# Rank-one term inside the products, normalisation on ScalarE, joined statistics, maxima by quarters, and every second pair by rows in a graph-plus-experts kernel

## The chip, the cores and the metric

The kernel runs on one core of a Trainium2 chip. The metric is the time of one execution in device microseconds (us); the figure for a kernel is the median of its runs. Engines are named as in the profile: PE is TensorE's matmul side and PEld its weight load, DVE is VectorE, ACT is ScalarE, POOL is GpSimd and SP is SyncE, which here only issues transfers.

## The reference

With N = 8192 nodes of 128 features and a dense 8192 x 8192 matrix `adj`, four steps follow one another, each on a layer norm of the rows:

```python
# step 1: graph layer
nbr  = adj @ n;  edge = einsum('ij,ji->i', adj, adj)[:, None]
x = x + concatenate((n, nbr, edge), 1) @ W0 + bias0
# step 2: 8 experts, top 2 of a softmax over router logits, gelu
x = x + (n1 + moe0(n1))
# step 3: normalised graph layer, d = rsqrt(rowsum(adj) + 1)
x = x + d * ((adj + I) @ (d * (n2 @ W1))) + bias1
# step 4: 8 experts, top 2 of gate logits, relu
x = x + moe1(n3)
...
```

`adj` (268 MB) is read twice, once for step 1 and once for step 3. Both `adj @ n` and the diagonal of `adj @ adj`, called the edge sum here, come out of the first pass.

## The kernel before

The program is a row of blocks; all engines meet at the end of each.

**Setup and pass 1** (lines 283 to 684). x is loaded, its row statistics are taken (`bn_stats`, `bn_aggr`, then an inverse root by integer start and three Newton steps in `rsqrt_steps`), and g0 holds the normalised rows. Its last column is set to 1, so that the product with `adj` also gives row sums; w_self and w_nbr have their last row subtracted for that. The matrix is cut into 16 x 16 tiles of 512 x 512 (1 MiB). A unit (i, j) with i < j reads tile "b" and its mirror "a", a diagonal unit only "b": 120 pair units and 16 diagonal ones, in eight groups of two rows of tiles. For a unit, PE multiplies tile "a" with g0 in plain fp32 (`plain`, line 654) and tile "b" as a sum of three products of rounded parts (`split`, lines 645 to 648). ACT rounds "b" to `hi` (line 484), DVE subtracts for `lo` (line 583). For the edge sum DVE multiplies "a" elementwise with the other tile in its layout (`products`, line 575) into `prod`, and POOL adds the four products of a pair to `accP` (line 548); `prod` has two halves, so DVE waits for POOL's adds of two units earlier. The other tile's layout comes from PE, which turns "b" in four banks `PT` (`turn`, line 618), or, for pairs with `pairs % 3 == 1`, from a third tile "r" loaded from a second copy of the matrix laid out by rows, which ACT copies to `PT` (`copy_rows`, line 494). Tiles pass through a ring of six slots; SP issues the next load when the tile six places back is used up.

**Between the passes** (lines 717 to 922). The rows are in 16 panels of 4 blocks of 128. *Accumulation:* DVE reduces the edge sums (line 779); PE turns g0 panel by panel (line 879), ACT copies the turned panel (line 743), PE forms the two products with w_nbr and w_self (lines 891, 892); DVE adds x and bias from `bt` (line 787), adds w_edge times the edge sum to each block (line 794) and takes `bn_stats` (line 799). *Statistics:* 64 `bn_aggr` (line 805) and the inverse root. *Normalisation loop:* DVE writes the normalised panel `nb` (line 817), PE turns it (line 904), ACT rounds it to n1H (line 752), DVE subtracts for n1L (line 824), PE forms the router's logits in banks 6 and 7 (lines 914, 915), POOL adds `nb` to xn. *Gates:* once all logits are there, DVE joins their two parts, takes 64 `max` (line 840) and 64 `max_index` (line 843), then the softmax and the combine weights.

**Then** come the first experts, a block before pass 2 that again has 64 `bn_aggr` (line 1186), and pass 2 with the second experts inside it, which ends the kernel.

Of the kernel before, what the change touches and what calls it, by code (L numbers as in the profile page):

```python
# [19 lines left out]
F32 = mybir.dt.float32  # L20
# [4 lines left out]
ALU = mybir.AluOpType  # L25
# [69 lines left out]

def program(nc, x, adj_tiles, adj_rows, w_gnn0, bias_gnn0, router_t, w1_0, b1_0, w2_0, b2_0,
# [18 lines left out]
    with ExitStack() as keep:  # L115
# [40 lines left out]
        w_edge = sbu("w_edge", [P, P])  # L156
# [33 lines left out]
        with ExitStack() as st:  # L190
# [4 lines left out]
            with ExitStack() as stz:  # L195
                sbz = maker(stz)
                accT_place = sbz("accT_place", [P, N])
                sbv = sbz
                stats2 = sbv("stats2", [P, BLOCKS, 6])
                bt = sbv("bt", [P, 4, W])  # L200
                nb = sbv("nb", [P, 4, W])
                lg = sbv("lg", [P, BLOCKS, E])
                mx = sbv("mx", [P, BLOCKS, E])
                ix = sbv("ix", [P, BLOCKS, E], U32)
                pr = sbv("pr", [P, BLOCKS, E])
                cw = sbv("cw", [P, BLOCKS, E])
                cwT = sbv("cwT", [P, W])
                sums_by_block = sbv("sums_by_block", [BLOCKS, P])
                nTa = sbv("nTa", [P, 2, W])
# [67 lines left out]
        g0_done = sem("g0_done")  # L277

# [8 lines left out]
        def setup_scalar(act, first_split):  # L287
            loads = [(w_self, w_gnn0[0:P, :]), (w_last_self, w_gnn0[P - 1, :].partition_broadcast(P)), (w_nbr, w_gnn0[P:2 * P, :]),
                     (w_last, w_gnn0[2 * P - 1, :].partition_broadcast(P)),
                     (w_edge, w_gnn0[2 * P, :].partition_broadcast(P)),  # L290
# [32 lines left out]
        def setup_vector(v):  # L323
# [7 lines left out]
            ch.sync()  # L331
            for b in range(BLOCKS):
                ch.mark(nc.vector.bn_aggr(mv[:, b, :], stats[:, b, :]))
            ch.sync()
            ch.mark(nc.vector.tensor_scalar(vpe[:], mv[:, :, 1], EPS, None, ALU.add))
# [15 lines left out]
            v.wait_ge(small_in, 16 * 16)  # L351
            ch.mark(nc.vector.tensor_tensor(w_self[:], w_self[:], w_last_self[:], ALU.subtract))
# [45 lines left out]
        for u in units:  # L398
            u.turns, u.reads = turns, reads
            u.tile_b = len(tiles)  # L400
            tiles.append((u, "b"))
            if not u.diag and pairs % 3 == 1:
                u.tile_r = len(tiles)
                tiles.append((u, "r"))
                reads += BPP
            else:
                turns += BPP
            if not u.diag:
                u.tile_a = len(tiles)
                tiles.append((u, "a"))  # L410
                u.pair = pairs
                pairs += 1
# [32 lines left out]
        with nc.Block() as block:  # L445
            @block.sync
            def _(sp):
                setup_sync(sp)
                for t, (u, side) in enumerate(tiles):
# [15 lines left out]
                    sp.dma_start(slot(t), src).then_inc(raw_in[t % RING1], 16)  # L465

# [228 lines left out]
        x1_summed = sem("x1_summed")  # L695
        n1_ready = sem("n1_ready")
# [14 lines left out]
        LAG = 2  # L711

# [4 lines left out]
        with nc.Block() as block:  # L717
# [20 lines left out]
            def _(act):  # L738
# [11 lines left out]
                for p in range(PANELS):  # L750
                    act.wait_ge(n1_turned, p + 1)
                    nc.scalar.activation(n1H[:, p * W:(p + 1) * W], bank[2 + p % 4][:], ACT.Copy).then_inc(n1H_done, 1)
# [23 lines left out]
            def _(v):  # L776
# [4 lines left out]
                ch.mark(nc.vector.tensor_tensor(e_sum[:], e_sum[:], e_cols[:], ALU.add))  # L781
                for p in range(PANELS + 1):
# [5 lines left out]
                    if p >= 1:  # L788
                        q = p - 1
                        v.wait_ge(x1_summed, q + 1)  # L790
                        if q == 0:
                            ch.sync()
                        for b in range(q * BPP, (q + 1) * BPP):
                            ch.mark(nc.vector.scalar_tensor_tensor(out=xn[:, b, :], in0=w_edge[:],
                                                                   scalar=e_sum[:, b:b + 1], in1=xn[:, b, :],
                                                                   op0=ALU.mult, op1=ALU.add))
                        ch.sync()
                        for b in range(q * BPP, (q + 1) * BPP):
                            ch.mark(nc.vector.bn_stats(stats2[:, b, :], xn[:, b, :]))
# [4 lines left out]
                for b in range(BLOCKS):  # L804
                    ch.mark(nc.vector.bn_aggr(mv[:, b, :], stats2[:, b, :]))
                ch.sync()
                ch.mark(nc.vector.tensor_scalar(vpe[:], mv[:, :, 1], EPS, None, ALU.add))
                rsqrt_steps(nc, ch, vpe[:], rstd[:], tmp[:])
                ch.sync()
                for p in range(PANELS + LAG):  # L810
                    if p < PANELS:
                        if p >= 4:
                            v.wait_ge(n1_turned, p - 3)
                            v.wait_ge(xn_done, p - 3)
                        for b in range(BPP):
                            blk = p * BPP + b
                            ins = nc.vector.tensor_scalar(nb[:, p % 4, b * P:(b + 1) * P], xn[:, blk, :],
                                                          mv[:, blk, 0:1], rstd[:, blk:blk + 1],
                                                          ALU.subtract, ALU.mult)
                        ins.then_inc(n1_ready, 1)  # L820
                    if p >= LAG:
                        q = p - LAG
                        v.wait_ge(n1H_done, q + 1)
                        nc.vector.tensor_tensor(n1L[:, q * W:(q + 1) * W], bank[2 + q % 4][:],
                                                n1H[:, q * W:(q + 1) * W].bitcast(F32), ALU.subtract
                                                ).then_inc(n1L_done, 1)
# [4 lines left out]
                v.wait_ge(logits_done, PANELS)  # L831
                for half in range(2):
                    blocks = lg[:, half * BLOCKS // 2:(half + 1) * BLOCKS // 2, :]
                    parts = bank[6 + half][:].rearrange("p (b s e) -> p b s e", s=2, e=E)
                    ch.mark(nc.vector.tensor_copy(blocks, parts[:, :, 0, :]))
                    ch.sync()
                    ch.mark(nc.vector.tensor_tensor(blocks, blocks, parts[:, :, 1, :], ALU.add))
                ch.sync()
                for b in range(BLOCKS):
                    ch.mark(nc.vector.max(mx[:, b, :], lg[:, b, :]))  # L840
                ch.sync()
                for b in range(BLOCKS):
                    ch.mark(nc.vector.max_index(ix[:, b, :], mx[:, b, :], lg[:, b, :]))
# [29 lines left out]
            def _(pe):  # L873
                for p in range(PANELS + 1):
# [23 lines left out]
                for p in range(PANELS + LAG):  # L898
# [8 lines left out]
                    if p >= LAG:  # L907
                        q = p - LAG
                        pe.wait_ge(n1L_done, q + 1)
                        for blk in range(q * BPP, (q + 1) * BPP):  # L910
                            cols = slice(blk * P, (blk + 1) * P)
                            at = blk % (BLOCKS // 2) * 2 * E
                            dst = bank[6 + blk // (BLOCKS // 2)]
# [218 lines left out]
        with nc.Block() as block:  # L1132
# [49 lines left out]
            def _(v):  # L1182
                ch = Chain(v, dve, dve_count[0])
                v.wait_ge(stats3_done, PANELS)
                for b in range(BLOCKS):
                    ch.mark(nc.vector.bn_aggr(mv[:, b, :], stats3[:, b, :]))
                ch.sync()
                ch.mark(nc.vector.tensor_scalar(vpe[:], mv[:, :, 1], EPS, None, ALU.add))
# [464 lines left out]
```

## Time and profile before

| | |
|---|---|
| median of 3 runs | 2630.0 us (2628.25 to 2635.35) |
| the profiled execution's own time | 2632.9 us |
| its span, first to last instruction | 2631.1 us, mean granted clock 0.968 |
| busy in the span | PE 2435.8, DVE 2369.9, ACT 1353.0, POOL 903.8 us |

A row of a timeline gives the start, the duration, the engine, the line and the operation of an instruction or of a run of equal ones (x8), and in square brackets the idle time ahead of it and what ended that. Runs of equal instructions on DVE and ACT overlap a little, so the distance from start to start is the price of one in a row. A plain fp32 matmul shows as two instructions. PEclk is TensorE's granted clock as a share of 2.4 GHz.

### The profile page before, as it was taken

What the parts mean: (1) busy time and instruction counts of PE and PEld (TensorE: products, weight loads), DVE (VectorE), ACT (ScalarE), POOL (GpSimd) and SP (SyncE); (2) the same over time, 40 slices, a digit from 0 to 9 for tenths busy, and PEclk for the clock granted to TensorE, in tenths of its full rate; (3) what the DMA queues carried; (4) which work ended last, traced back from release to release, by engine and by line L of the source; (5) the groups of instructions that cost most, each with busy time, mean ns of one, the idle gap of its engine ahead of it and who ended that gap; (6) DMA issues with size and microseconds to landing.
All of it is one profiled execution on the core that took longest, in us unless ns stands there. A gap on an engine that the chain in (4) does not pass through costs nothing. (4 is left out here: it accounts for less than half of the span.)

```text
span 2631.1 us, 36574 instructions
## 1 busy us (share of the span) xinstructions
PE 2435.8 (93%) x10845; PEld 1840.3 (70%) x10845; DVE 2369.9 (90%) x4684; ACT 1353.0 (51%) x1746; POOL 903.8 (34%) x559
## 2 busy tenths in 40 slices
PE   2999999999999999659994799999999999999998
PEld 2666766766676777557763677777777778777775
DVE  7888989999898998978889899999999999999997
ACT  3333433433333442138884666656666666666653
POOL 1999799797878775310005100000000000000000
PEclk9999999999999999659997899999999999999999
DMA  6888888888888783126552797777777777777751
GB/s 231 334 333 333 313 334 335 304 335 302 333 308 333 292 307 132 42 57 162 160 155 90 292 349 273 271 270 257 267 286 273 263 262 281 272 267 284 270 210 61
DMA packets 208757, 673.23 MB, mean 256 GB/s; under 512 B 15377, under 2 KB 118881, under 8 KB 137953
## 3 DMA queue, kind: packets, MB, share of 16 engines
q1 hardware_dynamic: 204482, 669.90, 70.6%
q10 hardware_dynamic: 4128, 1.61, 0.3%
q8 instruction: 63, 1.03, 0.1%
q14 instruction: 84, 0.69, 0.1%
HBM read 662.51 MB, written 8.95 MB: 255 GB/s over the span
## 5 line engine op out<-in xcount | busy, mean ns | idle before, releaser
L548 POOL TENSOR_TENSOR accP<-accP,prod 128x512 f32<-128x512 f32 x450 | 763.9, 1698 | 72.2 <-DVE e_rows L575 12.3
L1338 ACT ACTIVATE hi<-raw 128x1024 fp32r<-128x1024 f32 x512 | 538.4, 1059 | 322.8 <-PE bank L1545 312.4
L1386 DVE TENSOR_TENSOR lo<-raw,hi 128x1024 fp32r<-128x1024 f32 x512 | 607.7, 1218 | 64.7 <-ACT hi L1338 54.6
L484 ACT ACTIVATE hi<-raw 128x1024 fp32r<-128x1024 f32 x272 | 287.6, 1060 | 549.0 <-PE bank L648 534.7
L583 DVE TENSOR_TENSOR lo<-raw,hi 128x1024 fp32r<-128x1024 f32 x272 | 510.8, 1917 | 0.2 <-ACT hi L484 0.2
L654 PE MATMUL bank<-raw,g 128*128 128x512 f32 x960 | 433.1, 594 | 0.0
L575 DVE CUSTOM_DVE_ANT_0 prod<-bank,raw 128x512 f32<-128x512 f32 x544 | 343.5, 684 | 90.3 <-PE bank L618 84.7
L1543 PE MATMUL bank<-hi,gH 128*128 128x512 f32 x1024 | 401.0, 392 | 11.1 <-DVE lo L1386 11.0
L1544 PE MATMUL bank<-lo,gH 128*128 128x512 f32 x1024 | 399.7, 390 | 0.0
L1545 PE MATMUL bank<-hi,gL 128*128 128x512 f32 x1024 | 399.6, 390 | 0.0
L654 PEld LDWEIGHTS bank<-raw,g 128*128 128x128 f32 x960 | 177.0, 191 | 176.1 <-issue 173.0
L645 PE MATMUL bank<-hi,iwH 128*128 128x512 f32 x544 | 263.2, 484 | 18.8 <-POOL iwL L532 18.8
L1543 PEld LDWEIGHTS bank<-hi,gH 128*128 128x128 f32 x1024 | 192.8, 188 | 53.6 <-DVE lo L1386 12.7
L1545 PEld LDWEIGHTS bank<-hi,gL 128*128 128x128 f32 x1024 | 192.8, 188 | 41.1
L1544 PEld LDWEIGHTS bank<-lo,gH 128*128 128x128 f32 x1024 | 192.8, 188 | 40.7
L618 PE MATMUL bank<-ident,raw 128*128 128x128 f32 x1536 | 190.7, 279 | 28.2 <-DMA raw<-adj_tiles 28.2
L648 PE MATMUL bank<-hi,iwL 128*128 128x512 f32 x544 | 214.1, 394 | 0.0
L647 PE MATMUL bank<-lo,iwH 128*128 128x512 f32 x544 | 212.8, 391 | 0.0
L618 PEld LDWEIGHTS bank<-ident,raw 128*128 128x128 f32 x1536 | 179.7, 144 | 39.8 <-issue 28.2
L1393 DVE SCALAR_TENSOR_TENSOR h<-bank,b1s,cb 128x512 f32<-128x512 f32 x256 | 190.4, 744 | 4.3 <-PE bank L1554 2.5
L1400 DVE SCALAR_TENSOR_TENSOR hL<-h,hH 128x512 fp32r<-128x512 f32 x256 | 175.0, 684 | 6.7 <-ACT hH L1344 6.7
L1344 ACT ACTIVATE hH<-h 128x512 fp32r<-128x512 f32 x256 | 157.7, 617 | 28.1 <-PE bank L1567 25.3
(210 smaller groups left out, 3437.8 us busy)
## 6 DMA issues: line engine op xcount, KB each, us to landing
raw<-adj_tiles SPq DMA_DIRECT2D x512, 1024.0 KB, 5.3
cb<-c_dram SPq DMA_DIRECT2D x256, 256.0 KB, 5.5
raw<-adj_rows SPq DMA_DIRECT2D x40, 1024.0 KB, 7.0
bt<-x SPq DMA_DIRECT2D x16, 256.0 KB, 2.8
xb_dram<-xn SPq DMA_DIRECT2D x16, 256.0 KB, 2.3
nb<-xb_dram SPq DMA_DIRECT2D x16, 256.0 KB, 5.3
out<-oT SPq DMA_DIRECT2D x16, 256.0 KB, 2.5
stage<-w ACTq DMA_DIRECT2D x2, 512.0 KB, 15.8
```

The source lines that it names most:

```text
L484: nc.scalar.activation(hi[:, unit % HS, :], slot(u.tile_b)[:, h * HALF:(h + 1) * HALF], ACT.Copy).then_inc(hi_done, 1)
L548: nc.gpsimd.tensor_tensor(acc, old, prod[:, u.n % 2, m * W:(m + 1) * W], ALU.add).then_inc(acc_step, 1)
L575: nc.vector.tensor_tensor_reduce(prod[:, u.n % 2, m * W:(m + 1) * W], PT[m][:], slot(t)[:, m * W:(m + 1) * W], 1.0, 0.0, ALU.mult, ALU.add ...
L583: nc.vector.tensor_tensor(lo[:, unit % HS, :], slot(u.tile_b)[:, h * HALF:(h + 1) * HALF], hi[:, unit % HS, :].bitcast(F32), ALU.subtract) ...
L618: last = nc.tensor.transpose(PT[m][:, b * P:(b + 1) * P], slot(u.tile_b)[:, b * W + m * P:b * W + (m + 1) * P], ident[:])
L645: nc.tensor.matmul(dst[:], wh, hi[:, unit % HS, cols], start=begins and h == 0 and b == 0, stop=False)
L654: last = nc.tensor.matmul(OI[u.ii][:], g0[:, u.j * BPP + b, :], slot(u.tile_a)[:, b * W:(b + 1) * W], start=False, stop=end)
L1338: nc.scalar.activation(hi3[:, (2 * t + h) % 4, :], raw3[:, t % RING3, h * HALF:(h + 1) * HALF], ACT.Copy).then_inc(hi3_done, 1)
L1386: nc.vector.tensor_tensor(lo3[:, slot, :], raw3[:, t % RING3, h * HALF:(h + 1) * HALF], hi3[:, slot, :].bitcast(F32), ALU.subtract).then_i ...
L1543: nc.tensor.matmul(OG[odd][:], gH[:, blk], hi3[:, unit, cols], start=first, stop=False)
L1544: nc.tensor.matmul(OG[odd][:], gH[:, blk], lo3[:, unit, cols], start=False, stop=False)
L1545: last = nc.tensor.matmul(OG[odd][:], gL[:, blk], hi3[:, unit, cols], start=False, stop=end)
```

## The change

- *Pairs by rows:* `pairs % 2 == 1` takes the place of `pairs % 3 == 1`: 60 pairs instead of 40 load tile "r" and are copied by ACT instead of being turned by PE.
- *Rank-one term:* w_edge is no longer a tile. A small transfer at the end of pass 1's list on SP puts this row of the weights into the last row of w_self, and DVE writes the edge sums to g0's last column. PE's existing products then contain the term. PE waits at the start of the block for both.
- *Statistics:* `moments`, seven DVE instructions over all 64 blocks that join the two halves that `bn_stats` leaves, takes the place of 64 `bn_aggr` and one addition, at all three places.
- *Normalisation:* ACT writes `nb` with a scale and a bias per row (`shift1`, one more DVE instruction), interleaved with its n1H copies.
- *Maxima:* logits go to four banks (`LGB`), and DVE takes the maxima of a quarter after the n1L of panels 5, 9, 13 and 15. The Newton step of dinv moves ahead of the loop.

```diff
-            if not u.diag and pairs % 3 == 1:
+            if not u.diag and pairs % 2 == 1:
...
+                sp.wait_ge(w_self_rest, 1)
+                sp.dma_start(w_self[P - 1:P, :], w_gnn0[2 * P, :].rearrange("(o d) -> o d", o=1)
+                             ).then_inc(w_edge_in, 16)
...
+def moments(nc, ch, stats, mean, v, t):
+    ch.sync()
+    ch.mark(nc.vector.tensor_tensor(t, stats[:, :, 1], stats[:, :, 4], ALU.subtract))
+    ch.mark(nc.vector.tensor_tensor(v, stats[:, :, 2], stats[:, :, 5], ALU.add))
+    ch.mark(nc.vector.tensor_tensor(mean, stats[:, :, 1], stats[:, :, 4], ALU.add))
+    ch.sync()
+    ch.mark(nc.vector.tensor_tensor(t, t, t, ALU.mult))
+    ch.mark(nc.vector.tensor_scalar(v, v, 1.0 / P, EPS, ALU.mult, ALU.add))
+    ch.mark(nc.vector.tensor_scalar(mean, mean, 0.5, None, ALU.mult))
+    ch.sync()
+    ch.mark(nc.vector.scalar_tensor_tensor(out=v, in0=t, scalar=0.25, in1=v, op0=ALU.mult, op1=ALU.add))
...
-                ch.mark(nc.vector.tensor_tensor(e_sum[:], e_sum[:], e_cols[:], ALU.add))
+                nc.vector.tensor_tensor(g0[:, :, P - 1:P], e_sum[:].unsqueeze(2), e_cols[:].unsqueeze(2), ALU.add
+                                        ).then_inc(e_placed, 1)
...
-                for b in range(BLOCKS):
-                    ch.mark(nc.vector.bn_aggr(mv[:, b, :], stats2[:, b, :]))
-                ch.sync()
-                ch.mark(nc.vector.tensor_scalar(vpe[:], mv[:, :, 1], EPS, None, ALU.add))
+                moments(nc, ch, stats2, mv[:, :, 0], vpe[:], tmp[:])
...
+                act.wait_ge(shift1_ready, 1)
+                for p in range(PANELS + 1):
+                    if p < PANELS:
+                        if p >= 4:
+                            act.wait_ge(n1_turned, p - 3)
+                            act.wait_ge(xn_done, p - 3)
+                        for b in range(BPP):
+                            blk = p * BPP + b
+                            ins = nc.scalar.activation(nb[:, p % 4, b * P:(b + 1) * P], xn[:, blk, :], ACT.Identity,
+                                                       bias=shift1[:, blk:blk + 1], scale=rstd[:, blk:blk + 1])
+                        ins.then_inc(n1_ready, 1)
+                    if p >= 1:
+                        q = p - 1
+                        act.wait_ge(n1_turned, q + 1)
...
+                for q in range(PANELS):
+                    v.wait_ge(n1H_done, q + 1)
...
+                    if q % 4 == 1 and q > 4:
+                        maxima(q // 4 - 1)
+                maxima(3)
...
+                pe.wait_ge(e_placed, 1)
+                pe.wait_ge(w_edge_in, 16)
```

How the order moves on the engines is shown at three places. First SP in pass 1, the loads of tiles, before and now:

```order
L465 DMA raw<-adj_tiles 128x2048 x5
L465 DMA raw<-adj_rows 128x2048
L465 DMA raw<-adj_tiles 128x2048 x6
L465 DMA raw<-adj_rows 128x2048
L465 DMA raw<-adj_tiles 128x2048 x6
```

```order
L477 DMA raw<-adj_tiles 128x2048 x5
L477 DMA raw<-adj_rows 128x2048
L477 DMA raw<-adj_tiles 128x2048 x4
L477 DMA raw<-adj_rows 128x2048
L477 DMA raw<-adj_tiles 128x2048 x4
```

A tile by rows now follows after four other tiles instead of six, that is in every second pair.

Second DVE at the start of the block between the passes, before and now (`xn<-bank,bt` adds a panel to x and bias, `g` is g0):

```order
L779 TENSOR_REDUCE e_sum<-e_rows 128x64
L781 TENSOR_TENSOR e_sum<-e_sum,e_cols 128x64
L787 TENSOR_TENSOR xn<-bank,bt 128x512 x2
L794 SCALAR_TENSOR_TENSOR xn<-w_edge,e_sum,xn 128x128 x4
L799 BN_STATS stats<-xn 128x6 x4
```

```order
L809 TENSOR_REDUCE e_sum<-e_rows 128x64
L811 TENSOR_TENSOR g<-e_sum,e_cols 128x64
L818 TENSOR_TENSOR xn<-bank,bt 128x512 x2
L823 BN_STATS stats<-xn 128x6 x4
L818 TENSOR_TENSOR xn<-bank,bt 128x512
```

The four multiply-adds of a panel are gone from DVE, and the edge sums go to g0, which PE turns first.

Third DVE from the last panels of the normalisation loop to the gates, before, and the first quarter of the maxima now:

```order
L817 TENSOR_SCALAR nb<-xn,mv,rstd 128x128 x4
L824 TENSOR_TENSOR n1L<-bank,n1H 128x512 x3
L828 RECIPROCAL dinv<-dinv 128x64
...
L835 COPY lg<-bank 128x256
L837 TENSOR_TENSOR lg<-lg,bank 128x256
L835 COPY lg<-bank 128x256
L837 TENSOR_TENSOR lg<-lg,bank 128x256
L840 MAX mx<-lg 128x8 x64
L843 MAX_INDEX ix<-mx,lg 128x8 x64
```

```order
L854 TENSOR_TENSOR n1L<-bank,n1H 128x512 x6
L842 COPY lg<-bank 128x128
L844 TENSOR_TENSOR lg<-lg,bank 128x128
L847 MAX mx<-lg 128x8 x16
L850 MAX_INDEX ix<-mx,lg 128x8 x16
L854 TENSOR_TENSOR n1L<-bank,n1H 128x512 x4
```

A quarter of the maxima now stands between two stretches of n1L, and `nb` is off DVE.

## Rows read from the trace of the kernel before

**Rows 1.** Windows by stage: length; busy time per engine (instructions); PEclk, DMA share, GB/s.

```profile
50.70:1027.50 976.80, 975.53 (x4232) 670.49 (x4232) 881.50 (x1431) 384.65 (x450) 807.55 (x480) 0.99 0.83 312
1027.50:1086.50 59.00, 40.65 (x321) 37.78 (x321) 55.23 (x148) 12.62 (x19) 24.98 (x18) 0.93 0.30 91
1094.70:1138.00 43.30, 40.41 (x192) 39.52 (x192) 36.89 (x85) 10.84 (x17) 20.37 (x16) 0.50 0.00 1
```

**Rows 2.** Waits in pass 1, DVE's: us in total, times, longest.

```profile
DVE prod L575 <- PE bank L618: 84.7, 75, 2.1
DVE prod L575 <- POOL accP L548: 5.0, 3, 2.6
```

**Rows 3.** Timeline of PE in pass 1: plain products of three pairs.

```profile
307.50 3.60 PE L654 MATMUL bank<-raw,g 128*128 128x512 f32 x8
...
315.42 3.60 PE L654 MATMUL bank<-raw,g 128*128 128x512 f32 x8
321.62 3.59 PE L654 MATMUL bank<-raw,g 128*128 128x512 f32 x8
```

**Rows 4.** Timeline of DVE and POOL in the same stretch.

```profile
314.45 0.69 DVE L575 CUSTOM_DVE_ANT_0 prod<-bank,raw 128x512 f32<-128x512 f32 x1 [1.14 <-PE bank L618]
...
321.15 0.68 DVE L575 CUSTOM_DVE_ANT_0 prod<-bank,raw 128x512 f32<-128x512 f32 x1
...
328.57 0.69 DVE L575 CUSTOM_DVE_ANT_0 prod<-bank,raw 128x512 f32<-128x512 f32 x1
...
315.23 15.85 POOL L548 TENSOR_TENSOR accP<-accP,prod 128x512 f32<-128x512 f32 x9 [0.76 <-DVE e_rows L575]
```

**Rows 5.** Window of 4 us in pass 1 (columns as in rows 1).

```profile
347.00:351.00 4.00, 4.00 (x24) 3.37 (x23) 2.54 (x2) 2.03 (x2) 3.71 (x3) 1.00 1.00 412
```

**Rows 6.** Timeline of the accumulation: its start on DVE and PE, its end on DVE.

```profile
1028.13 1.93 DVE L779 TENSOR_REDUCE e_sum<-e_rows 128x64 f32<-128x1024 f32 x1 [0.34 <-PEq L445]
...
1028.12 1.06 PE L879 MATMUL bank<-ident,g 128*128 128x128 f32 x8 [0.87 <-PEq L445]
...
1031.32 0.60 PE L879 MATMUL bank<-ident,g 128*128 128x128 f32 x4
1033.54 0.60 PE L879 MATMUL bank<-ident,g 128*128 128x128 f32 x4
...
1086.49 0.22 DVE L803 TENSOR_SCALAR rowsum<-bank 128x64 f32<-128x64 f32 x1
```

**Rows 7.** Groups of instructions: busy us, mean ns of one; idle before and its releaser.

```profile
L799 DVE BATCH_NORM_STATS2 stats<-xn 128x6 f32<-128x128 f32 x64 | 14.0, 281 | 0.5
...
L787 DVE TENSOR_TENSOR xn<-bank,bt 128x512 f32<-128x512 f32 x16 | 10.8, 675 | 2.8 <-POOL bt L763 1.9 <-PE bank L892 0.9
...
L752 ACT ACTIVATE n1H<-bank 128x512 fp32r<-128x512 f32 x16 | 9.6, 597 | 37.1 <-PE bank L904 37.1
```

**Rows 8.** Timeline from the accumulation's end to the normalisation, DVE and POOL.

```profile
1070.09 5.89 DVE L794 SCALAR_TENSOR_TENSOR xn<-w_edge,e_sum,xn 128x128 f32<-128x128 f32 x4
...
1073.19 2.38 POOL L767 TENSOR_TENSOR w2L<-stage,w2H 128x1024 fp32r<-128x1024 f32 x1
...
1086.64 4.30 DVE L805 BATCH_NORM_AGGREGATE mv<-stats 128x2 f32<-128x6 f32 x64
...
1091.20 0.19 DVE L72 TENSOR_SCALAR tmp<-vpe 128x64 int32<-128x64 int32 x1
...
1094.68 5.07 DVE L817 TENSOR_SCALAR nb<-xn,mv,rstd 128x128 f32<-128x128 f32 x12
```

**Rows 9.** Timeline of ACT in setup: it normalises 28 blocks.

```profile
36.47 10.88 ACT L303 ACTIVATE g<-accT,shift,rstd 128x128 f32<-128x128 f32 x28 [3.84 <-DVE shift L338]
```

**Rows 10.** Timeline of DVE over the gates' maxima.

```profile
1138.02 0.42 DVE L835 COPY lg<-bank 128x256 f32<-128x256 f32 x1 [2.12 <-PE bank L915]
...
1139.72 4.44 DVE L840 MAX8 mx<-lg 128x8 f32<-128x8 f32 x64
...
1152.89 0.67 DVE L844 TENSOR_TENSOR pr<-lg,mx 128x512 f32<-128x512 f32 x1
```

More of the change, by code:

```diff
@@ L207, in program @@
                 cwT = sbv("cwT", [P, W])
+                shift1 = sbv("shift1", [P, BLOCKS])
                 sums_by_block = sbv("sums_by_block", [BLOCKS, P])
@@ L277, in program @@
         g0_done = sem("g0_done")
+        w_self_rest = sem("w_self_rest")
+        w_edge_in = sem("w_edge_in")
+        e_placed = sem("e_placed")
         SHARE = 36
@@ L749, in _ @@
                 nc.scalar.activation(dinv[:], rowsum[:], ACT.Sqrt).then_inc(root_done, 1)
-                for p in range(PANELS):
-                    act.wait_ge(n1_turned, p + 1)
-                    nc.scalar.activation(n1H[:, p * W:(p + 1) * W], bank[2 + p % 4][:], ACT.Copy).then_inc(n1H_done, 1)
+                act.wait_ge(shift1_ready, 1)
[12 more added lines that the diff above has]
+                        act.wait_ge(n1_turned, q + 1)
+                        nc.scalar.activation(n1H[:, q * W:(q + 1) * W], bank[2 + q % 4][:], ACT.Copy
+                                             ).then_inc(n1H_done, 1)
                 act.wait_ge(shifted, 1)
@@ L790, in _ @@
                         v.wait_ge(x1_summed, q + 1)
[L791 to L797, printed above, removed]
                         for b in range(q * BPP, (q + 1) * BPP):
@@ L803, in _ @@
                 nc.vector.tensor_scalar(rowsum[:], bank[7][:, 0:BLOCKS], 1.0, None, ALU.add).then_inc(root_in, 1)
-                for b in range(BLOCKS):
-                    ch.mark(nc.vector.bn_aggr(mv[:, b, :], stats2[:, b, :]))
-                ch.sync()
-                ch.mark(nc.vector.tensor_scalar(vpe[:], mv[:, :, 1], EPS, None, ALU.add))
+                moments(nc, ch, stats2, mv[:, :, 0], vpe[:], tmp[:])
                 rsqrt_steps(nc, ch, vpe[:], rstd[:], tmp[:])
                 ch.sync()
[L810 to L826, printed above, removed]
+                nc.vector.scalar_tensor_tensor(out=shift1[:], in0=mv[:, :, 0], scalar=-1.0, in1=rstd[:],
+                                               op0=ALU.mult, op1=ALU.mult).then_inc(shift1_ready, 1)
                 v.wait_ge(root_done, 1)
@@ L1184, in _ @@
                 v.wait_ge(stats3_done, PANELS)
[L1185 to L1188, printed above, removed]
+                moments(nc, ch, stats3, mv[:, :, 0], vpe[:], tmp[:])
                 rsqrt_steps(nc, ch, vpe[:], rstd[:], tmp[:])
```

41 lines of the change are left out of this document (21 added, 20 removed).

## Prediction

> **What bounds the kernel now.** I read the busy time by stage first, then the waits and the timeline inside the stages that the change touches. In pass 1 PE works for 975.5 of 976.8 us at a granted clock of 0.99, its upper level [rows 1]: PE is the bound there, and whatever leaves PE shortens the pass until something else is as late. Between the passes nothing is full for long: the accumulation has DVE busy for 55.2 of 59.0 us [rows 1], so DVE sets its pace; the normalisation loop has PE busy for 40.4 of 43.3 us at a granted clock of 0.50, the lower level [rows 1]; the maxima are DVE alone, after the last logits [rows 10]. The sum is made against the profiled execution's own 2632.9 us, which is 2.9 above the median of 2630.0; I take that off at the end.
>
> **Pairs by rows.** From one plain product to the next PE needs 315.42 - 307.50 = 7.92 us when the next pair is turned, and 321.62 - 315.42 = 6.20 when it comes by rows [rows 3]: the turn is worth 1.72. Twenty pairs change sides: 20 x 1.72 = 34.4 us off PE. Three things could be late next.
>
> *DVE* needs 321.15 - 314.45 = 6.70 us for one pair and 328.57 - 321.15 = 7.42 for the next, which also adds a finished panel: 14.12 for two [rows 4]. PE will need 7.92 + 6.20 = 14.12 for two. So DVE's idle time at the turns, 84.7 us in 75 waits [rows 2], disappears, but PE needn't wait: DVE's `lo` of a pair is ready one stage ahead of its use.
>
> *POOL* does nine adds in 15.85 us, 1.76 each, so 7.0 a pair; with the pause of 0.76 ahead of them counted it is 7.4 [rows 4]. A pair will come every 7.06 us. At 7.3 POOL would fall behind by 0.24 us a pair, 6.7 us over the longest group (29 pairs, 28 steps). It has room: four of the nine adds begun at 315.23 end near 322.3, and the product that needs that half of `prod` starts at 328.57 [rows 4], 6.2 us later; the diagonal units between groups, which have no adds, let it catch up. DVE waited for POOL three times, 5.0 us in all [rows 2].
>
> *The transfers.* Two pairs will need five tiles of 1.0486 MB in 14.12 us: 371 GB/s. Three pairs now need seven, 7.34 MB in 7.92 + 7.92 + 6.20 = 22.04 us: 333 GB/s. With all 16 engines busy a stretch moved 412 GB/s [rows 5]; the pass's mean of 312 at a share of 0.83 [rows 1] gives 376 at a full share. So the five tiles fit, at 90 to 99%. The ring still holds 6 / 2.5 pairs, 17 us. SP's order has only the small w_self transfer added, behind the last tile, and PE asks for it a block later: nothing. ACT's 80 more copies lie beside PE: ACT is busy for 385 of 977 us [rows 1].
>
> For these three I take 1.4 us off: **33 us** gained. Bounds: 35 at best; at worst, if POOL's 7.3 a pair became the pace from the start, (22.04 / 3 - 7.3) x 120 = 5.
>
> The Trainium skill, "DMA: Bandwidth & Descriptors", Specifications, puts what one core gets from HBM at about 358 GB/s. By that figure two pairs would take 14.65 us and this term would be 3 us. The stretch at 412 GB/s [rows 5] is over it, but for 4 us alone; that 371 holds over a whole pass no row shows.
>
> **Accumulation.** DVE loses the four multiply-adds of a panel, and PE becomes the pace: its turns of two panels stand 1033.54 - 1031.32 = 2.22 us apart where nothing holds it up [rows 6]. The new wait: PE's first turn stands behind DVE's reduction, which ends at 1030.06 [rows 6], and the write to g0 (under 0.3), so it starts at 1030.4 instead of 1028.12; all of PE's block queues behind it. Then: turns of two panels and the first products 3.2 us (1028.12 to 1031.32), fourteen periods of 2.22 are 31.1, the last products 1.8: 1066.5. DVE's add and statistics of the last panel, 0.68 and under 1.1 us [rows 7], end by 1068.0; the instruction that stands there now starts at 1086.49 [rows 6]. That is 18.5 us. I take off 1 because PE will have been idle for 3 us when it starts and may begin at the lower clock: **17.5 us**. Bounds 15 to 19.
>
> **Statistics.** The 64 aggregations and one addition take 1091.20 - 1086.64 = 4.56 us [rows 8]. `moments` has seven instructions of the size of the 14 that follow, which take (1094.68 - 1091.20) / 14 = 0.25 each [rows 8]: 1.75 if each waits for the one ahead, 0.75 if only its three steps count; I take 1.5, a gain of 3.0. In setup and before pass 2 this stands on the path alone: **6 us** for the two. Between the passes `shift1` gives 0.3 back. There POOL's two weight remainders will end about when `moments` starts; beside the present ones four multiply-adds were held for 5.89 us [rows 8]. I take 1.2 us for this, since only the second remainder can overlap, bounds 0 to 4.5: **1.5 us**.
>
> **Normalisation.** ACT's price is 10.88 / 28 = 0.39 us a block [rows 9], 1.55 a panel, and with the n1H copy of 0.6 [rows 7] it is 2.2. PE at the lower clock needs 40.4 / 16 = 2.5 a panel [rows 1], so PE stays the pace and moving `nb` off DVE gains **0**. If the clock were granted at 1.00 there, ACT's 2.2 would set it: 5 us gained. The maxima that now stand between the n1L hold DVE for 4 us at a time, while PE has two panels of logits in hand, 5 us; should POOL slow them, 2 us a quarter could show, 6 in all.
>
> **Maxima.** From the last logits to the softmax it is 1152.89 - 1138.02 = 14.87 us [rows 10]. One quarter is two copies and adds under 0.9, 16 maxima at 4.44 / 64, 1.1 us, and 16 indices at (1152.89 - 1144.16) / 64, 2.2 us [rows 10]: 4.2. That is 10.7; I take **10**.
>
> **Sum.** 33 + 17.5 + 6 + 1.5 + 0 + 10 = 68 us. 2632.9 - 68 = 2564.9 for an execution like the profiled one, and 2562 against the median.
>
> **Rivals.**
>
> *POOL becomes pass 1's pace*: 5 us gained there instead of 33, so 2562 + 28 = 2590. For it: POOL has almost no pause now. Against it: DVE's few waits for it [rows 2]. Chance 0.10.
>
> *The transfers become its pace.* Midway between the 333 GB/s held now and the 376 of a full share is 355: two pairs in 14.77 us, 60 x 14.77 = 886 against 120 x 22.04 / 3 = 882 now, so 4 us lost instead of 33 gained: 2562 + 37 = 2599. For it: no long stretch holds more than 333. Against it: the 412 GB/s of rows 5. Chance 0.05. The skill's page named above would have 2592.
>
> *PE runs the accumulation at the lower clock.* It does so in the loop that follows [rows 1], where it is almost always busy, but with products only 16 and 8 columns wide. Then each of 16 panels costs 2.2 us more: 2562 + 35 = 2597. Against it: 0.93 granted in this stage now [rows 1] with PE less busy than it will be. Chance 0.05.
>
> *Slower.* The 333 GB/s that pass 1 holds now is all that the transfers give. Two pairs then take 5.243 / 333 = 15.74 us, 60 x 15.74 = 944 against 882 now: 62 us lost, 35 gained elsewhere, 2630 + 27 = 2657. It decides from below 344 GB/s (60 x 15.25 = 915). Against it stand rows 5 and that PE now never waits for a tile. Chance 0.03.
>
> *Nothing to measure.* Several of these at once, a gain under 8 us: 0.02.
>
> **How the numbers follow.** My forecast, every term within its bounds, has 0.75. With the best of all terms it is 2 (pass 1), 1.5 (accumulation), 1.6 and 2 (statistics), 5 (loop) and 0.7 (maxima), some 13 us, below 2562: 2549. The upper end must take in POOL's pace, with some of the other bounds: 2593. Left out are the transfers, the clock, the slower case and the last, 0.15, and a few ends that add up. A measurement of this kernel can tell about 0.3% (8 us) from no change: faster 0.95, within it 0.02, slower 0.03.
>
> **What would show it.** Pass 1 about 33 us shorter with PE still full and without waits for tiles; if DVE (held by POOL) or SP's loads release PE there, one of the first two rivals holds. The rowsum instruction some 18 us closer to its block's start; the loop still 43 us with PE at 0.50; one quarter of maxima, about 4 us, after the last logits. The sum is wrong if pass 1's PE has pauses, or if ACT, not PE, sets the loop.

## Result and the profile after

The changed kernel takes 2571.6 us (median; 2569.1 to 2573.1) against 2629.2 for the kernel before on the same chip: a ratio of 0.978 with a 95% interval of 0.976 to 0.979. It is faster by 57.7 us; 2562 was forecast. The profiled executions, on which the sum was made, went from 2632.9 to 2569.1 us, their spans from 2631.1 to 2567.3: 63.8 us less, where the terms came to 68.

Windows by stage of the changed kernel (columns as in [rows 1]): pass 1 from the first product of rounded parts to the reduction of the edge sums, the accumulation, and the normalisation loop.

```profile
46.71:999.54 952.83, 943.11 (x3912) 634.33 (x3912) 885.54 (x1431) 429.86 (x530) 809.61 (x480) 0.99 0.90 342
999.54:1041.48 41.94, 37.53 (x321) 37.04 (x321) 25.64 (x83) 12.72 (x19) 24.44 (x18) 0.96 0.35 103
1046.80:1090.33 43.53, 40.44 (x192) 39.56 (x192) 23.90 (x171) 35.06 (x81) 20.30 (x16) 0.50 0.00 1
```

Beside [rows 1] PE is no longer full in pass 1: 9.7 us of 952.8 are missing. The rest is as forecast: the accumulation is now PE's, DVE is half idle in it, the loop is still 43.5 us at 0.50, and ACT has DVE's normalisation.

Timelines of the changed kernel: the joined statistics in setup and between the passes (first instruction, and the one behind the last), the accumulation's start and end, the loop's start, and the last quarter of the maxima with what follows it.

```profile
27.39 0.27 DVE L99 TENSOR_TENSOR tmp<-stats 128x64 f32<-128x64 f32 x1
...
28.78 0.20 DVE L72 TENSOR_SCALAR tmp<-vpe 128x64 int32<-128x64 int32 x1
...
999.54 1.86 DVE L809 TENSOR_REDUCE e_sum<-e_rows 128x64 f32<-128x1024 f32 x1 [0.49 <-PEq L457]
...
1001.77 1.97 PE L896 MATMUL bank<-ident,g 128*128 128x128 f32 x8 [2.75 <-DVE g L811]
...
1041.48 0.22 DVE L827 TENSOR_SCALAR rowsum<-bank 128x64 f32<-128x64 f32 x1
1041.62 0.35 DVE L99 TENSOR_TENSOR tmp<-stats 128x64 f32<-128x64 f32 x1
...
1043.09 0.19 DVE L72 TENSOR_SCALAR tmp<-vpe 128x64 int32<-128x64 int32 x1
...
1046.83 3.19 ACT L775 ACTIVATE nb<-xn,shift,rstd 128x128 f32<-128x128 f32 x8 [4.83 <-DVE shift L831]
...
1090.33 0.29 DVE L842 COPY lg<-bank 128x128 f32<-128x128 f32 x1 [3.07 <-PE bank L932]
...
1094.39 0.67 DVE L859 TENSOR_TENSOR pr<-lg,mx 128x512 f32<-128x512 f32 x1
```

The seven joined instructions take 28.78 - 27.39 = 1.4 us where the 64 aggregations and one addition took 4.6 ([rows 8] shows them between the passes); ahead of pass 2 they take 1.4 as well. The accumulation, from the reduction to the rowsum instruction, takes 41.94 us instead of 1086.49 - 1028.13 = 58.36 [rows 6]; from the last logits to the softmax it is 4.06 instead of 14.87 [rows 10].

Term by term, from such starts in both traces:

| | forecast | measured |
|---|---|---|
| pass 1 | 33 | 24.6 |
| accumulation | 17.5 | 16.4 |
| statistics in setup and ahead of pass 2 | 6 | 6.4 |
| statistics between the passes | 1.5 | 2.8 |
| loop | 0 | -0.2 |
| maxima | 10 | 10.8 |
| elsewhere (x landed earlier in setup 0.75, first experts 2.5, behind it -0.4) | 0 | 2.8 |
| sum | 68 | 63.8 |

The one term that is off is pass 1. Waits in the changed kernel's pass 1 (us in total, times, longest), to be read beside [rows 2]:

```profile
DVE prod L590 <- PE bank L633: 36.0, 40, 2.8
DVE prod L590 <- POOL accP L563: 21.7, 17, 2.7
PE bank L660 <- DVE lo L598: 5.9, 6, 1.7
PE bank L679 <- DVE e_rows L590: 2.7, 4, 0.8
```

PE stands still for 9.2 us, 8.6 of them for DVE, and DVE now waits for POOL 17 times. The timeline says where. DVE's first product of every second pair late in the second group; then the change from the first group to the second: on PE the products of the second diagonal unit (L660) and the column sums (L679), on POOL the last additions of the first group and the first of the second, and on DVE the second diagonal unit's `lo`:

```profile
397.89 0.69 DVE L590 CUSTOM_DVE_ANT_0 prod<-bank,raw 128x512 f32<-128x512 f32 x1 [1.22 <-POOL accP L563]
...
412.42 0.69 DVE L590 CUSTOM_DVE_ANT_0 prod<-bank,raw 128x512 f32<-128x512 f32 x1 [1.18 <-POOL accP L563]
...
269.94 0.47 PE L660 MATMUL bank<-hi,iwH 128*128 128x512 f32 x1 [1.45 <-DVE lo L598]
...
272.07 0.50 PE L660 MATMUL bank<-hi,iwH 128*128 128x512 f32 x1 [0.52 <-DVE lo L598]
...
274.51 1.95 PE L679 MATMUL bank<-ones,accP 128*128 128x1 f32 x16 [0.77 <-DVE e_rows L590]
...
254.24 16.70 POOL L563 TENSOR_TENSOR accP<-accP,prod 128x512 f32<-128x512 f32 x9
279.73 1.27 POOL L563 TENSOR_TENSOR accP<-prod 128x512 f32<-128x512 f32 x1 [8.80 <-DVE e_rows L590]
...
268.26 3.75 DVE L598 TENSOR_TENSOR lo<-raw,hi 128x1024 fp32r<-128x1024 f32 x2
```

The same `lo` in the kernel before:

```profile
277.00 2.34 DVE L583 TENSOR_TENSOR lo<-raw,hi 128x1024 fp32r<-128x1024 f32 x2
```

Late in such a group two pairs take DVE and POOL 412.42 - 397.89 = 14.53 us, while PE does them in 14.09. DVE waits for POOL once in each two pairs and falls back; its `lo` was ready 3 to 6 us ahead of PE in the middle of the groups and 1.3 to 1.7 for the last pair of the three groups named below. The two diagonal units that follow cost PE 4.5 us each and DVE more, and there PE stops: 2.74 us at this change. POOL works on beyond the group's end, until 254.24 + 16.70 = 270.94, and the second diagonal unit's `lo`, which runs beside it, takes 3.75 us. Three changes (the first two, and the one behind the fourth group) hold 2.74 + 2.98 + 2.53 = 8.25 us of stops, and at all three this `lo` takes 3.75; at the other four it takes 2.35 to 2.6, and the stops are 0.1 to 0.35 each, as in the kernel before. The length of a group alone does not decide it: the third group, longer than the fourth, ends with DVE's lead whole, and why was not traced.

### The profile page after: what moved, and what is told of

Its sections match the earlier page's. It is cut to its first block and busy times, and to the rows that moved or that the text cites. A ratio compares the mean times of both kernels' runs of the same rounds, so it can differ in the third digit from the quotient of the medians.

```text
span 2567.3 us, 35803 instructions
## 1 busy us (share of the span) xinstructions
PE 2398.7 (93%) x10525; PEld 1802.5 (70%) x10525; DVE 2312.0 (90%) x4387; ACT 1422.8 (55%) x1890; POOL 905.7 (35%) x559
## 5 line engine op out<-in xcount | busy, mean ns | idle before, releaser
L660 PE MATMUL bank<-hi,iwH 128*128 128x512 f32 x544 | 263.5, 484 | 21.0 <-POOL iwL L547 15.0
L633 PE MATMUL bank<-ident,raw 128*128 128x128 f32 x1216 | 148.9, 277 | 28.0 <-DMA raw<-adj_tiles 28.0
L633 PEld LDWEIGHTS bank<-ident,raw 128*128 128x128 f32 x1216 | 140.5, 143 | 37.6 <-issue 28.2
```

Of the source, the lines that this page charges most:

```text
L633: last = nc.tensor.transpose(PT[m][:, b * P:(b + 1) * P], slot(u.tile_b)[:, b * W + m * P:b * W + (m + 1) * P], ident[:])
L660: nc.tensor.matmul(dst[:], wh, hi[:, unit % HS, cols], start=begins and h == 0 and b == 0, stop=False)
```

## Experiments

All ran beside the kernel before on the same chip; its median was 2628.6 to 2632.2 us beside them, so the ratios are what compares. The stage times are distances between the same starts as above, in each kernel's profiled execution; "stops" is PE's idle time inside pass 1.

| kernel | median, us | ratio (95% interval) | pass 1 | stops | loop |
|---|---|---|---|---|---|
| before | 2629.2 | 1 | 977.5 | 1.0 | 43.3 |
| changed | 2571.6 | 0.978 (0.976 to 0.979) | 952.8 | 9.2 | 43.5 |
| e1 rows only | 2611.1 | 0.993 (0.991 to 0.994) | 953.6 | 10.8 | 43.3 |
| e2 three halves | 2566.3 | 0.976 (0.974 to 0.977) | 948.1 | 5.5 | 43.5 |
| e3 three adds | 2563.2 | 0.974 (0.973 to 0.976) | 942.9 | 2.2 | 43.5 |
| e4 plain ahead | 2573.5 | 0.977 (0.976 to 0.979) | 953.0 | 10.9 | 43.5 |
| e5 spread | 2555.1 | 0.972 (0.971 to 0.974) | 935.0 | 1.8 | 43.5 |
| e6 two of three | 2568.3 | 0.977 (0.975 to 0.978) | 949.2 | 34.1 | 43.5 |
| e7 busy before the loop | 2574.2 | 0.979 (0.978 to 0.981) | 953.8 | 11.1 | 43.1 |
| e8 nb on DVE | 2583.3 | 0.982 (0.981 to 0.984) | 953.9 | 7.8 | 49.5 |
| e9 busy in the loop | 2551.7 | 0.969 (0.968 to 0.971) | 937.4 | 1.4 | 39.8 |
| e10 four of seven | 2552.5 | 0.970 (0.969 to 0.971) | 938.4 | 6.8 | 43.5 |

### Is the shortfall in the pairs by rows themselves?

```diff
-            if not u.diag and pairs % 3 == 1:
+            if not u.diag and pairs % 2 == 1:
```

(on the kernel before, nothing else)

> The kernel before with one edit: every second pair by rows. In the changed kernel's trace pass 1 (first product with the rounded parts to the reduction of the edge sums) went from 977.5 to 952.8 us, 24.6 us less where 33 were forecast. If that is the edit's own effect, this kernel stands 24.6 us under the kernel before, near 2604.6, with pass 1 at about 952.8 and PE standing still some 8 us at the ends of the groups. If something else of the change (the small transfer behind the tiles, the joined statistics ahead of the pass) cost the missing 8 us, it comes to about 2596 with pass 1 at 944.5.

Pass 1 is 953.6 us, as in the changed kernel, and the whole 21 us under the kernel before. The edit brings 24 us by itself; nothing else in the change took the missing 8. Its waits:

```profile
DVE prod L575 <- POOL accP L548: 22.7, 19, 1.3
...
PE bank L645 <- DVE lo L583: 6.7, 8, 1.7
```

The same two waits, nearly to the number. The profiled executions differ by 25 us, the medians by 21: executions of one kernel lie up to 10 us apart. One source is setup, which waits for x to land: it took 46.7 to 49.4 us in the profiles of the kernels in which it is the same.

### POOL or DVE? A third half of the product tile

```diff
-                    if u.n >= 2 and not units[u.n - 2].diag:
-                        v.wait_ge(acc_step, steps_after[u.n - 2])
+                    if u.n >= 3 and not units[u.n - 3].diag:
+                        v.wait_ge(acc_step, steps_after[u.n - 3])
...
-                            prod[:, u.n % 2, m * W:(m + 1) * W], PT[m][:], slot(t)[:, m * W:(m + 1) * W], 1.0, 0.0,
+                            prodh(u.n)[:, m * W:(m + 1) * W], PT[m][:], slot(t)[:, m * W:(m + 1) * W], 1.0, 0.0,
```

> The changed kernel with three halves of the product tile instead of two; the third lies where the first experts' weights wait, which are therefore loaded after pass 1 (the load of 1 MB moves there too). Theory POOL: in a long group POOL takes 7.28 us a pair against PE's 7.06, DVE has to wait for it and loses its lead, and then the two diagonal units (4.5 us each on PE, some 7 on DVE) stand still for 2.5 to 3 us in three of the seven group changes, 8.3 us in all. With a third half DVE need not wait, so pass 1 falls from 952.8 to about 945 and the time from 2571.5 to about 2564. Rival DVE: DVE itself is as full as PE and never regains its lead, so it comes short at the diagonal units with or without POOL; then pass 1 stays at 952 to 953 and the time at 2571.

The third half lies in the tile `stage`, so a wait of DVE for POOL stands under `prod` or `stage`. Waits of e2 in pass 1; then POOL's first addition of its third group, and the second diagonal unit's `lo` at the first change:

```profile
DVE stage L590 <- POOL accP L563: 4.8, 4, 1.3
...
DVE prod L590 <- POOL accP L563: 3.5, 3, 1.2
...
PE bank L660 <- DVE lo L598: 1.9, 4, 0.5
...
PE bank L679 <- POOL accP L563: 1.3, 2, 1.0
```

```profile
464.44 1.28 POOL L563 TENSOR_TENSOR accP<-prod 128x512 f32<-128x512 f32 x1 [4.25 <-DVE e_rows L590]
...
264.77 4.12 DVE L598 TENSOR_TENSOR lo<-raw,hi 128x1024 fp32r<-128x1024 f32 x2
```

DVE's waits for POOL fell from 21.7 us in 17 to 4.8 + 3.5 = 8.3 us in 7, and pass 1 is 4.7 us shorter: theory POOL, but little more than half of what I expected. The stops fell to 1.3, 1.9 and 1.3 us at the three changes. The first change says what is left: in the first group DVE waits for POOL not once and keeps its lead of 4.4 us to the last pair, and PE still stops for 1.3 of the 2.74 us. POOL works on into the diagonal units (its pause behind the second group is 4.25 us, 7.62 in the changed kernel at this place), the second diagonal unit's `lo` takes 4.12 us beside it, and PE's column sums wait for POOL itself. So POOL's lag reaches PE in two ways, through DVE's lost lead and through this slow `lo`; a third half relieves the first alone. A buffer lets the slow engine lag; it doesn't make it faster.

### Less work for POOL

```diff
-                steps += 0 if u.diag else 3 if new else 4
+                steps += 0 if u.diag else 3
...
-                    for m in range(1 if fresh[u.n] else 0, BPP):
+                    for m in range(1, BPP):
```

> The changed kernel with three of a pair's four additions on POOL; a quarter of the column part of the edge sums is left out. POOL then has some 5.5 us of work in 7.06. Theory POOL: no lag, no stops at the group changes beyond the 0.1 to 0.35 us that the kernel before has there: pass 1 about 945, the time about 2563. Rival DVE: DVE's subtraction is also less disturbed, so this run alone does not exclude it, but then a gain here comes with none in the run with three halves. Rival transfers (tiles by rows come late): no change, 952.8 and 2571.

Pass 1 is 942.9 us, 34.6 less than before: the forecast's best case, 35, to within half a microsecond. No row of PE waiting for `lo` is left (the second diagonal unit's takes 2.35 us at the first change), and POOL pauses after every second pair:

```profile
PE bank L679 <- DVE e_rows L590: 1.5, 3, 0.5
...
PE bank L679 <- POOL accP L563: 0.3, 1, 0.3
```

```profile
831.53 10.81 POOL L563 TENSOR_TENSOR accP<-accP,prod 128x512 f32<-128x512 f32 x6 [3.29 <-DVE e_rows L590]
```

So POOL's additions are what the shortfall hangs on. The transfers, which are the same as in the changed kernel, are not.

### Other work for PE in the place of its stop

```diff
+                    second = u.diag and u.ii == 1
+                    early = u.n >= 2 and units[u.n - 1].diag
+                    if second or not u.diag and not early:
+                        w = units[u.n + 1] if second else u
+                        landed(pe, w.tile_a)
+                        plain(w, range(BPP)).then_inc(plain_done, 1)
                     split(u)
```

> The changed kernel with the plain product of the pair behind the diagonal units (3 us of PE's work that needs nothing of DVE) put ahead of the second diagonal unit's products with the rounded parts. Theory POOL and rival DVE alike: PE waits there because DVE is behind, so work in that place fills the gap: of the 8.3 us some 6 to 8 go, pass 1 about 946, the time about 2565. If PE were stopped by a transfer there instead, the plain product would wait as well and nothing is gained (2571).

This failed, and it taught most. Pass 1 is 953.0, nothing gained. PE, POOL at the same change, and DVE's waits for POOL:

```profile
268.43 0.47 PE L660 MATMUL bank<-hi,iwH 128*128 128x512 f32 x1 [1.55 <-DVE lo L598]
...
285.52 1.29 POOL L563 TENSOR_TENSOR accP<-prod 128x512 f32<-128x512 f32 x1 [8.80 <-DVE e_rows L590]
```

```profile
DVE prod L590 <- POOL accP L563: 39.6, 34, 1.2
```

PE's stop moved from the second diagonal unit to the first, POOL's pause is 8.80 us to the digit as in the changed kernel, and DVE waits for POOL twice as often. I had read PE's stop as the loss. It is where the loss shows: POOL's chain of additions sets a long group, and its pause at the change is what has to shrink.

### A pause for POOL inside the group

```diff
-            for i, j in [(a, a), (a + 1, a + 1), (a, a + 1)] + [(i, j) for j in range(a + 2, PANELS)
-                                                               for i in (a, a + 1)]:
+            rest = [(a, a + 1)] + [(i, j) for j in range(a + 2, PANELS) for i in (a, a + 1)]
+            half = len(rest) // 2 if len(rest) > 1 else 0
+            for i, j in [(a, a)] + rest[:half] + [(a + 1, a + 1)] + rest[half:]:
```

> The changed kernel with the second diagonal unit of each group moved from the group's start to its middle. Theory POOL, as the first four runs leave it: POOL's chain of additions (7.28 us a pair) is what sets a long group, PE's stop at the group change is only where it shows, and POOL stands idle for 8 to 10 us at each change while two diagonal units, which have no additions, go by. With one of them in the middle POOL catches up there (4.5 us against 0.22 lost a pair) and its pause at the change is shorter: stops gone, pass 1 from 952.8 to about 943 to 945, the time to about 2563. Rival: a diagonal unit anywhere costs PE a stop, since DVE needs 5 to 7 us for it against PE's 4.5; then pass 1 stays near 952.

Pass 1 is 935.0 us, better than expected, and the whole 2555.1. Waits of e5, then windows of 4 us behind the change from the first group, of the changed kernel and of e5:

```profile
DVE prod L595 <- POOL accP L568: 12.0, 10, 1.3
...
PE bank L665 <- DVE lo L603: 0.9, 1, 0.9
```

```profile
274.00:278.00 4.00, 3.48 (x20) 2.76 (x21) 2.73 (x4) 1.50 (x4) 0.00 (x0) 0.97 0.56 201
278.00:282.00 4.00, 4.00 (x8) 1.62 (x6) 3.66 (x9) 3.68 (x6) 2.12 (x2) 0.61 0.97 387
```

```profile
270.00:274.00 4.00, 3.88 (x19) 2.79 (x17) 4.00 (x10) 0.00 (x0) 1.58 (x2) 1.00 0.48 188
274.00:278.00 4.00, 4.00 (x32) 3.52 (x32) 4.00 (x5) 2.54 (x5) 3.86 (x2) 1.00 1.02 422
```

The stops are gone (7.4 us). There is more: behind the two diagonal units and the column sums of the changed kernel PE was granted 0.61 in a stretch of 4 us, and the next pair took 1.7 to 1.8 us longer. That happened at four of the seven changes in the changed kernel, 7.0 us (four in the kernel before and three in e3 as well), and at none in e5. This part is not shown to be the edit's: with the changed kernel's own pass 1 the clock fell at two changes in e7 and at five in e8, and with e5's order at one in e9 and at four in e10, as the window behind e10's first change shows:

```profile
276.00:280.00 4.00, 4.00 (x24) 4.00 (x24) 3.98 (x7) 3.25 (x6) 3.71 (x3) 0.61 1.01 426
```

The last 3.4 of the 17.8 us I did not trace. Against the kernel before, the ratios of e5 and the changed kernel lie 0.005 apart, some 14 us.

### More pairs by rows

```diff
-            if not u.diag and pairs % 2 == 1:
+            if not u.diag and pairs % 3 != 2:
```

> The changed kernel with two of three pairs by rows (80 of 120). PE's own work would fall by 20 more turns, 34 us. Theory POOL: its chain of 7.28 us a pair takes over in every group; 112 steps inside the groups at 7.28 instead of 7.06, and PE stops at every long group's end: pass 1 at 945 to 955, no gain over the 952.8. Rival transfers: three pairs need eight tiles of 1.0486 MB; at 376 GB/s that is 22.3 us or 7.44 a pair, pass 1 near 965, with PE waiting for tiles rather than for DVE. If neither holds, pass 1 falls to about 920.

Pass 1 is 949.2, in the 945 to 955 of theory POOL. The first group's long stretch, and the waits:

```profile
100.00:255.00 155.00, 149.03 (x551) 93.80 (x550) 142.17 (x226) 77.03 (x103) 142.81 (x86) 1.00 0.98 390
```

```profile
DVE prod L590 <- POOL accP L563: 39.7, 34, 1.2
PE bank L660 <- DVE lo L598: 18.0, 19, 1.8
...
PE bank L669 <- DMA raw<-adj_tiles: 10.8, 13, 1.4
```

PE now stops for 34 us in all, which eats nearly all of the 20 x 1.75 = 35 us of turns saved. Two limits stand close together: POOL through DVE (18.0 us) and, for the first time, tiles (10.8 us), at 390 GB/s with the engines 98% busy.

With the spread order, four pairs of seven (`pairs % 7 in (1, 3, 5, 6)`):

> The kernel with the second diagonal unit in its group's middle and four pairs of seven by rows (68 of 120 instead of 60). PE alone would gain 8 x 1.75 = 14 us: pass 1 at 921. POOL's chain: 120 pairs at 7.28 are 874 us, its start, its end and its pauses at the changes 51 us: 925 at least. Transfers: 324 tiles of 1.0486 MB over 921 us are 369 GB/s on the mean, with 382 in the long groups, close to the 390 that two of three pairs by rows drew at a share of 0.98. By these pass 1 comes to 925 to 932, a gain of 3 to 10 us over 935.0; if two pairs of three in a row by rows bring PE's waits for tiles that the run with two of three showed (10.8 us), there is no gain.

Inconclusive. The profiled execution has pass 1 at 938.4, no gain over e5, with 6.8 us of stops; the median of the runs is 2552.5, a ratio of 0.970 (0.969 to 0.971) beside e5's 0.972 (0.971 to 0.974). The profiled execution was the longest of its five (2558.3), and PE was granted 0.50 at four changes in it for 17 us in all, 8.5 us of work by an estimate from this share, where e5's profile has none. If there is a gain, it is some 6 us by the ratios.

### The loop: what does moving the normalisation buy, and what does the clock cost?

e8 gives `nb` back to DVE, in DVE's list of the loop:

```diff
+                        for b in range(BPP):
+                            blk = p * BPP + b
+                            ins = nc.vector.tensor_scalar(nb[:, p % 4, b * P:(b + 1) * P], xn[:, blk, :],
+                                                          mv[:, blk, 0:1], rstd[:, blk:blk + 1],
+                                                          ALU.subtract, ALU.mult)
+                        ins.then_inc(n1_ready, 1)
```

> The changed kernel with the normalised panel written by DVE again, all else kept, the maxima by quarters among it. The forecast put the move to ACT at 0, since PE sets the loop. By that the loop stays at 43.5. Rival: the move made room for the quarters; DVE then has 36.9 us of work as before and three quarters of 4.06 in the loop, 49 us, and becomes its pace: the loop at 47 to 50 and the whole 4 to 6 us longer.

```profile
1051.26:1100.78 49.52, 40.86 (x192) 39.71 (x192) 46.14 (x231) 10.84 (x17) 20.40 (x16) 0.50 0.00 1
```

DVE is busy for 46.1 of 49.5 us and sets the loop: 6.0 us longer, and its start comes 1.4 later. (The whole is some 12 us longer; the trace puts 3.3 more into pass 2, which the edit does not touch.) The move to ACT is worth 7 us once the quarters are there; the forecast had booked it at 0. What it is worth without the quarters no run shows.

e7 keeps PE busy ahead of the loop, e9 in the loop too (on the spread order):

```diff
+                for k in range(10):
+                    nc.tensor.matmul(bank[6][:], ident[:], accT[:, k * W:(k + 1) * W], start=True, stop=True)
                 for p in range(PANELS + LAG):
...
+                        if p < 14:
+                            nc.tensor.matmul(bank[7][:], ident[:], accT[:, p * W:(p + 1) * W], start=True, stop=True)
```

> The changed kernel with ten products more on PE (128 x 512, result not used) in the stretch of the joined statistics, where PE has nothing to do. In the normalisation loop PE is granted 0.50 and sets the pace of 2.47 us a panel; the forecast said that at 1.00 ACT's 2.0 us a panel would set it and 5 us would go. Theory idle: PE is at the lower clock because it stood still for 9 us ahead of the loop; kept busy, it enters at 1.00 and the loop falls from 43.5 to about 36. Rival thin work: the loop's own products (16 and 8 columns) do not keep the upper clock; then the loop begins faster and falls back, or nothing changes: 42 to 43.5.

> The kernel with the second diagonal unit in its group's middle, and ten products on PE ahead of the loop as before, and one more product of 128 x 512 in each of the first fourteen panels of the loop itself (results not used). The ten products alone brought PE into the loop at a granted clock of 1.00; it fell to 0.50 after some 8 us and the loop stayed at 43.1. Theory thin work: the loop's own products, 16 and 8 columns wide, do not keep the upper clock; with a wide product in each panel PE stays at 1.00, needs 1.24 + 0.6 us a panel, and ACT's 2.0 us sets the loop: 35 to 37 us, and the time some 7 us under the 2555 of the kernel without them. Rival: the clock falls whatever stands in the loop, because PE then pauses in each panel; at 0.50 the added product costs 0.9 to 1.2 us a panel: the loop at 55 to 60 us, the time near 2570.

Windows of e7 (the statistics, and the loop's first 16.5 us):

```profile
1045.34:1050.71 5.37, 5.37 (x14) 2.47 (x13) 4.79 (x24) 0.26 (x1) 0.37 (x1) 1.00 0.60 195
1050.71:1056.21 5.50, 2.78 (x13) 1.27 (x12) 1.99 (x6) 5.50 (x14) 2.76 (x3) 1.00 0.00 0
1056.21:1061.71 5.50, 4.92 (x31) 4.84 (x29) 2.08 (x3) 5.50 (x15) 3.60 (x3) 0.64 0.01 3
1061.71:1067.21 5.50, 5.50 (x28) 5.50 (x28) 2.94 (x19) 5.06 (x13) 3.46 (x3) 0.50 0.00 0
```

Windows of e9 (the loop's fifth and seventh 5.5 us):

```profile
1055.64:1061.14 5.50, 5.50 (x40) 4.54 (x40) 5.23 (x53) 5.50 (x14) 3.26 (x3) 1.00 0.01 1
...
1066.64:1072.14 5.50, 3.28 (x21) 3.19 (x20) 3.68 (x38) 1.88 (x2) 0.22 (x1) 0.60 0.00 0
```

Theory idle fell: PE enters at 1.00 and loses it within 11 us, and the loop gains 0.5 us. With a wide product in each panel it keeps 1.00 until these products end, PE and ACT are both busy throughout, and the loop takes 39.8 us. That is 3.7 gained where 7 were expected: PE needs 2.16 us a panel where 1.84 were reckoned, and the last panels ran at 0.60 and 0.50. Whether it is the narrow products or the pauses that cost the clock in e7 these runs do not tell apart: at 1.00 the loop's own work leaves PE pauses (busy for 2.78 of 5.50 us), and e9's wide products are wide and fill them too. e9 beats both kernels: 0.969 of the time before.

## Why the prediction was right, and where it was not

**Direction and size.** 2562 was forecast and 2571.6 came, inside the stated range; none of the rivals came in the form stated. Of the 9.5 us between, 4.2 are in the terms. The rest lies in which executions were profiled: the forecast took 2.9 off because the profile of before was that much over its median, but the profile after stands 2.5 under its own.

**Pass 1: the step that failed** is POOL's, and it made the term 24.6 instead of 33. The price was right: 7.3 us a pair was written down, 7.28 was measured (14.53 to 14.59 for two pairs where DVE waits for POOL). So, nearly, was the loss: 0.24 a pair written down, 0.22 measured. What failed is "the diagonal units between groups, which have no adds, let it catch up". POOL does catch up there; DVE and PE pay for it. Between POOL and PE stands DVE: once POOL has used up its room, DVE waits for it and spends its own lead over PE, and two diagonal units in a row then ask 9 us of PE and more of DVE (products of 2.5 and `lo` of up to 4.3 each), the second `lo` beside POOL's late additions. The room was sized too large as well: 6.2 us at 0.24 a pair would last 25 pairs, but DVE's regular waits begin at the 21st, 19th and 13th pair of the three groups. The rival "POOL becomes the pace" was the right mechanism at under a third of its price, 8.3 us of stops instead of 28 (its 5 us left over is 5.6 by its own numbers). e3 shows that PE's side of the term (35) was sized right. e2 and e3 show that the stops hang on POOL, and these, 8.2 us more than in the kernel before, are nearly all of the 8.4 us missing.

Why POOL needs 7.28: an addition alone takes 1.27 us and starts 0.14 after the one ahead, so four are 5.65, and DVE's subtraction `lo`, 2.35 us when POOL is idle, costs POOL another 1.6 a pair: beside it an addition takes 2.1 us. The Trainium skill, "SBUF — State Buffer", SBUF: two separate sides, says of VectorE's instructions with two inputs from SBUF and GpSimd's that one of them holds the shared port and the other waits for its whole length. By that rule POOL would lose 2.35 a pair and need 8.0, as an estimate; this trace shows less (7.28), and both slow down, `lo` to 3.5 to 4.5 us.

**Transfers** held, as forecast: 371 GB/s are needed in the pair stretches, and the changed kernel's PE never waits for a tile in pass 1. A long stretch of its first group:

```profile
100.00:255.00 155.00, 155.00 (x617) 101.55 (x616) 146.55 (x230) 72.44 (x89) 142.82 (x86) 1.00 0.96 371
```

At e6's 390 GB/s in the same stretch PE did wait. The Trainium skill, "DMA: Bandwidth & Descriptors", Specifications, puts one core's share of HBM at about 358 GB/s; an estimate from that figure made 2592 of the time. The 371 GB/s measured over 155 us decide against it here.

**Accumulation.** 16.4 of 17.5, by the forecast's own mechanism: PE waits 2.75 us for the edge sums, then starts at the lower clock (its first eight turns take 1.97 us instead of 1.06 [rows 6]). Over the other kernels with this edit the stage took 42.2 to 43.4 us, so 15 to 16 is the typical gain, still inside the bounds.

**Statistics, loop, maxima** came as priced: 3.2 a place instead of 3.0, and 2.8 between the passes since POOL's second remainder ended 0.2 us after the joined instructions began, and only the first of them was held (0.35 us instead of 0.27). The loop stayed PE's at 0.50. The 0 for the normalisation's move was right as a difference of the whole change and wrong as a price of the step: e8 shows that the quarters would have cost 6 us of the loop without it.

**The first experts**, 2.5 us less, were not touched. e1, which changes nothing there, has 2.8 less from the softmax to the second statistics than the profile of before: that is the execution, not the change.

## What to carry over

When a pace-setting engine gets faster, look for the engine whose own pace lies within a few per cent of the new one, and follow its lag to the place where the rhythm changes: a lag that fits every buffer inside a long row of equal units can be paid at its end. Where an engine stops is not where the time is lost: filling PE's stop (e4) gave nothing, giving POOL a pause (e5) removed 7.4 us of stops, and pass 1 was 17.8 us shorter. And a step booked at nothing because another engine sets the pace can still be what makes room for the next step.

## What was not expected of the hardware

A PE that is busy without a pause can stay at the lower clock: in the loop (four transposes of 128 columns, eight products of 16 and 8 a panel) it was busy for 5.50 of 5.50 us in window after window and was granted 0.50 in all of them; with one product of 512 columns a panel it was granted 1.00 in the same place (e9). And the clock fell to 0.50 for 3 to 7 us behind the diagonal units and the one-column sums of a group change: at four of seven changes in the kernel before and in the changed one. It is not the two diagonal units alone: with one of them moved away it fell at none in e5, at one in e9 and at four in e10. Nor is it PE's stops alone: in the changed kernel it fell at two changes with stops and at two without. What decides it these runs do not show.
